# Last stage of a two-layer fp32 network: biases as two-row products, low halves taken from PSUM, first norm's rows on ScalarE, helper blocks between stages dropped

## The chip, the core and the metric

One core of a Trainium2 chip runs the whole program. Its engines are TensorE (PE in the profile; its weight loads are PEld), VectorE (DVE), ScalarE (ACT), GpSimd (POOL) and SyncE (SP, which here only issues DMAs). The metric is the device time of one execution in microseconds, the median of several runs. Every engine works through its own list of instructions in order; semaphores hold one back until another engine has done its part.

## The reference

Two layers, each with an adaptive norm ahead of a token mixer and ahead of a feed-forward part. The change touches the end of the second layer. With `attended` the attention's output, `h` its residual input and `x` the residual stream (4 batches of 1024 tokens, 256 features, 512 hidden), it computes:

```python
r = h + attended @ Wf.T + bf                          # B
on = _ln(r, g2, b2)                                   # first norm of the stage
y = r + relu(on @ Wr1.T + br1) @ Wr2.T + br2          # D, then E
x = x + ga * y
h2 = _layernorm(x) * (1 + cb) + sb                    # second norm of the stage
prev = h2 one token earlier, zero for the first
xr, xk = mu_r * h2 + (1 - mu_r) * prev, mu_k * h2 + (1 - mu_k) * prev
x = x + gb * sigmoid(xr @ W_r.T) * (square(relu(xk @ W_k.T)) @ W_v.T)    # R, K, V
```

## The kernel before

The program is a row of stages: modulation (`mod`), gated attention (`ga`), experts (`moe`), projections (`pj`), attention (`at`) and the last stage, `stage_tail` (`tl`). At the end of a stage's block all five engines meet at a barrier. Between stages stand helper blocks in which only GpSimd works: `clear_semaphores` (its barrier is line 110) sets the semaphores of the stage before to zero, five times, and `start_counters` (barrier at line 99) raises the counters of a stage with loops to one, three times.

An fp32 product is done as three products of a rounded high half and the low half left over (`product3`, lines 123 to 125). So each value that enters a product is written twice: the high half by ScalarE, the low half, value minus high half, by VectorE.

`stage_tail` handles the 4096 tokens as 8 chunks of 512 (4 tiles of 128). Its loop makes 11 turns; in turn `it` the engines work on chunk c0 = it (A and B), c1 = it - 1 (C, D, E), c2 = it - 2 (G and the token mixing) and c3 = it - 3 (R, K, V and the result). The letters are uses of the eight PSUM banks: A turns `attended` into feature rows, C the first norm's rows, G the second norm's rows; the others are the products marked above. Each engine's order is written out by hand, by the order of the calls in the loop at the end of its part; the list `uses` gives each use its bank, and `bank_read` says whose semaphore frees it. In one turn, in order:

- TensorE: A, C, R, K, B, D (four feature tiles), G, E, V.
- ScalarE: high halves of a; `normed` (each half of b twice, the whole value into `tmp`, then the high half); sigmoid and keys of c3; `hat_rows`, the second norm's rows of c2; `expanded` (D's ReLU, again twice); `turned`, `token_before` and `rows_high` of c2.
- VectorE: low halves of a and b, statistics and root of the second norm, low halves of k, `residual` (B plus h), statistics and root of the first norm, low halves of f, then four `mix` and `rows_low` of c2 with `with_residual` (y = E plus r, line 2625) and `product` (V times sigmoid) in between.
- GpSimd: power op of the second norm (line 2316), `bias_x` (x + ga * br2, line 2312), `bias_h` of the next chunk (h + bf, line 2300), power op of the first norm, `hat_rows` of the first norm (line 2322), `middle` (x + ga * y, lines 2341 and 2345), `result` (x + gb * product, lines 2330 and 2334).
- SyncE: loads of h (two slots) and x (four slots), stores of the finished x. The load of x for chunk c3 + 4 waits until the store out of the same slot has landed.

D's bias and the first norm's scale and bias are applied by ScalarE as it reads PSUM.

## Time and profile before

| what | value |
|---|---|
| runs | 3415.21 us, median of 3 (3412.75 to 3416.13) |
| profiled execution | 3414.09 us, its span 3412.3 us |
| busy, whole span | PE 91%, DVE 67%, ACT 39%, POOL 27% |
| last stage | from 3086.84 us to the end |
| mean granted TensorE clock, whole span | 0.947 |

The shares on the page are those of the whole span, in which attention and experts weigh most. The last stage has to be read by itself, in windows and timelines from 3086.84 us on. In a timeline row xN is N instructions merged, from the first's start to the last's end, and the bracket is the idle time ahead of it and what ended it. In a row of groups the number behind the first bar is the busy time, then the mean of one instruction in ns, and behind the second bar the engine's idle time just ahead of these instructions. Matmul durations overlap: what one costs is the spacing of starts.

### The profile page before, as it was taken

To read this page: it belongs to the slowest core of one execution; us is meant where nothing else is said; L and a number is where in the kernel's file an instruction comes from. 1 tells how busy PE (TensorE), PEld (TensorE's weight loads), DVE (VectorE), ACT (ScalarE), POOL (GpSimd) and SP (SyncE) were. 2 spreads that over 40 slices of the span, in tenths; PEclk is the share of its full clock that TensorE was granted. 3 is DMA by queue.
4 is the path that set the end of the run, shared out by engine and by line. 5 is a ranking of instruction groups with operands and counts; after the bars stand their busy time and mean duration, and the time that the engine had idled before them with its cause. 6 is when DMAs were issued, how large, how long until landed. Compare 5 with 4: busy or idle time off the path is not lost. (4 is left out here: it accounts for less than half of the span.)

```text
span 3412.3 us, 54683 instructions
## 1 busy us (share of the span) xinstructions
PE 3089.7 (91%) x18240; PEld 2540.9 (74%) x18240; DVE 2283.4 (67%) x4889; ACT 1322.2 (39%) x1860; POOL 931.6 (27%) x875
## 2 busy tenths in 40 slices
PE   3998875999999999987699999999999999995776
PEld 2777764877787787766388888888888888885776
DVE  4776646687677768648666666666666666644886
ACT  1444424232232223225344444444444444442564
POOL 0111110000000000002034444444444444456774
PEclk6999996999999999987799999999999999997888
DMA  3001005233223223334400000000000000002110
GB/s 118 19 21 36 25 14 183 73 112 95 77 90 107 92 73 111 96 102 143 127 20 19 18 18 17 17 17 18 18 18 18 18 18 18 19 1 62 32 44 25
DMA packets 152496, 183.59 MB, mean 54 GB/s; under 512 B 33173, under 2 KB 96277, under 8 KB 152349
## 3 DMA queue, kind: packets, MB, share of 16 engines
q1 hardware_dynamic: 151628, 181.34, 17.4%
q8 instruction: 79, 1.29, 0.2%
q10 hardware_dynamic: 720, 0.40, 0.1%
q14 instruction: 69, 0.56, 0.1%
HBM read 148.72 MB, written 32.93 MB: 53 GB/s over the span
## 5 line engine op out<-in xcount | busy, mean ns | idle before, releaser
L1982 PEld LDWEIGHTS at_out<-at_values,at_prob 128*128 128x128 f32 x8192 | 1000.2, 192 | 74.9 <-issue 1.8
L1982 PE MATMUL at_out<-at_values,at_prob 128*128 (+1 forms) x8192 | 1015.1, 276 | 0.0
L2049 DVE TENSOR_REDUCE at_half_max<-at_max 128x1 f32<-128x512 f32 x1024 | 659.1, 686 | 407.4 <-PE at_max L1947 401.5
L2024 ACT ACTIVATE at_prob<-at_score 128x1024 f32<-128x1024 f32 x512 | 524.4, 1024 | 724.1 <-PE at_score L1957 722.3
L1135 ACT ACTIVATE moe_hidden<-moe_hidden,moe_b 128x512 f32<-128x512 f32 x320 | 220.3, 691 | 653.8 <-PE moe_hidden L125 595.9
L1947 PE MATMUL at_max<-at_k_stack,at_q_stack 96*128 96x512 bf16 x1024 | 324.9, 386 | 31.8 <-DMA at_k_stack<-parts_dram 19.8
L1913 POOL TENSOR_TENSOR at_product<-at_mixed,at_weight 128x1024 f32<-128x1024 f32 x64 | 123.2, 1924 | 713.4 <-DVE at_weight L2105 713.4
L1957 PE MATMUL at_score<-at_q_stack,at_k_stack 120*128 120x512 bf16 x1024 | 306.7, 380 | 0.4 <-ACT at_prob L2024 0.4
L123 PE MATMUL moe_hidden<-moe_x_t_hi,moe_w_hi 128*128 128x512 f32 x640 | 256.1, 400 | 23.5 <-PEq L932 18.7
L123 PE MATMUL moe_y<-moe_scaled_hi,moe_w_hi 128*128 128x512 f32 x640 | 254.7, 398 | 0.0
L125 PE MATMUL moe_hidden<-moe_x_t_hi,moe_w_lo 128*128 128x512 f32 x640 | 254.6, 398 | 0.0
L125 PE MATMUL moe_y<-moe_scaled_hi,moe_w_lo 128*128 128x512 f32 x640 | 253.6, 396 | 0.0
L124 PE MATMUL moe_hidden<-moe_x_t_lo,moe_w_hi 128*128 128x512 f32 x640 | 253.5, 396 | 0.0
L124 PE MATMUL moe_y<-moe_scaled_lo,moe_w_hi 128*128 128x512 f32 x640 | 252.7, 395 | 0.0
L1328 DVE TENSOR_TENSOR moe_hidden<-moe_hidden,moe_spread 128x512 f32<-128x512 f32 x256 | 176.2, 688 | 92.2 <-ACT moe_hidden L1135 91.0
L1334 DVE TENSOR_TENSOR moe_scaled_lo<-moe_hidden,moe_scaled_hi 128x512 fp32r<-128x512 f32 x320 | 221.7, 693 | 11.0
L1025 POOL TENSOR_TENSOR moe_columns<-moe_columns 128x4 f32<-128x4 f32 x14 | 20.8, 1485 | 750.0 <-DVE moe_columns L1257 596.9
L1332 DVE CAST moe_scaled_hi<-moe_hidden 128x512 fp32r<-128x512 f32 x320 | 136.8, 428 | 113.4 <-PE moe_y L125 103.1
L1957 PEld LDWEIGHTS at_score<-at_q_stack,at_k_stack 120*128 120x128 bf16 x1024 | 98.6, 97 | 95.7 <-issue 2.3
L123 PEld LDWEIGHTS moe_hidden<-moe_x_t_hi,moe_w_hi 128*128 128x128 f32 x640 | 120.7, 189 | 54.4 <-issue 26.4
L1947 PEld LDWEIGHTS at_max<-at_k_stack,at_q_stack 96*128 96x128 bf16 x1024 | 100.7, 99 | 78.5 <-DVE at_half_max L2049 48.9
L1898 POOL TENSOR_TENSOR at_product<-at_mixed,at_score_row 128x1024 f32<-128x1024 f32 x64 | 138.7, 2166 | 72.3 <-ACT at_mixed L2017 63.9
(371 smaller groups left out, 5207.7 us busy)
## 6 DMA issues: line engine op xcount, KB each, us to landing
moe_spread<-expert_weights_dram SPq DMA_DIRECT2D x512, 128.0 KB, 2.9
parts_dram<-pj_parts SPq DMA_DIRECT2D x16, 768.0 KB, 3.5
at_q_stack<-parts_dram SPq DMA_DIRECT2D x384, 32.0 KB, 1.7
at_k_stack<-parts_dram SPq DMA_DIRECT2D x384, 32.0 KB, 1.7
moe_x<-x_ga_dram SPq DMA_DIRECT2D x16, 512.0 KB, 4.5
moe_load_staging<-in_moe_w_dram SPq DMA_DIRECT2D x16, 512.0 KB, 5.0
ga_x_ln<-in_x_dram SPq DMA_DIRECT2D x4, 1024.0 KB, 5.9
ga_x_res<-in_x_dram SPq DMA_DIRECT2D x4, 1024.0 KB, 5.8
```

Of the source, the lines that this page charges most:

```text
L123: pe.matmul(out, w_hi, m_hi, start=first, stop=False)
L124: pe.matmul(out, w_hi, m_lo, start=False, stop=False)
L125: return pe.matmul(out, w_lo, m_hi, start=False, stop=last)
L1135: act.activation(hidden[:, q % 2], hidden_ps[q % 2][:], ACT.Silu, bias=b1[:, q:q + 1]).then_inc(hidden_ready, 1)
L1328: vec.tensor_tensor(hidden[:, q % 2], hidden[:, q % 2], spread[q % RING][:], ALU.mult).then_inc(vec_step, step.one())
L1334: vec.tensor_tensor(scaled[1][:, q % LAG], hidden[:, q % 2], scaled[0][:, q % LAG].bitcast(F32), ALU.subtract).then_inc(scaled_ready, 1)
L1898: pool.tensor_tensor(product[:], mixed[head.half][:, :, 0:V_ALL].rearrange("p t (r d) -> p t r d", d=HEAD_DIM), score_row[:].unsqueeze(1). ...
L1947: pe.matmul(max_ps[half][:], q_stack[head.slot][0:STACK, t * P:(t + 1) * P], k_stack[head.slot][0:STACK, half * 512:(half + 1) * 512], sta ...
L1957: mm = pe.matmul(score_ps[j % 2][:, half * 512:(half + 1) * 512], k_stack[head.slot][0:FULL, j * P:(j + 1) * P], q_stack[head.slot][0:FULL ...
L1982: mm = pe.matmul(bank[:, place:place + V_USED], prob[head.half][:, j, t * P:(t + 1) * P], values[:, b * TILES + j, 0:V_USED], start=(j == ...
L2024: act.activation(prob[scoring.half][:, t], score_ps[t % 2][:], ACT.Exp).then_inc(prob_ready, 1)
L2049: vec.tensor_reduce(half_max[:, t, half:half + 1], max_ps[half][:], X_AXIS, ALU.max).then_inc(max_read, 1)
```

## The change

- Biases: bf, br2 and br1 are added inside the products. A preamble builds two rows of all biases, high and low half (`bias_rows`), with b2 folded through Wr1 into br1; every accumulation of B, D and E begins with a product of these two rows with two rows of ones. `bias_h`, `bias_x` and `gated_bias` go.
- The low halves of b and f and the square of k are computed from the PSUM bank itself; `tmp` and ScalarE's second pass go. The banks of C, D and K are freed by VectorE.
- The first norm's rows move from GpSimd to ScalarE, behind D's ReLU; VectorE computes the shift of both norms.
- Orders: D is split around G and ScalarE's `turned`; V stands ahead of E; on VectorE the two `squares` come together, both `product` earlier and `with_residual` last; on GpSimd `result` comes ahead of `middle`. The wait for x to land moves from `bias_x` (chunk c0) to `middle` (chunk c1).
- Helper blocks: the counters are raised by TensorE at the start of its own part, the semaphores of earlier stages are cleared by GpSimd in its part of the next stage.

```diff
-def start_counters(nc, room):
-    with nc.Block() as block:
-        @block.gpsimd
-        def _(pool):
-            for counter in room.counters:
-                pool.sem_inc(counter, START)
-    numbers = sorted({semaphore.num for semaphore in Room.raised})
+def start_counters(engine, room):
+    for counter in room.counters:
+        engine.sem_inc(counter, START)
+
+
+def retire_semaphores():
+
+    Room.retired += sorted({semaphore.num for semaphore in Room.raised})
     Room.raised.clear()
...
+
+def clear_retired(pool):
...
-                                       ("B", 0, 0, PAIRS), ("D", 1, 0, HT), ("G", 2, 0, KT),
-                                       ("E", 1, 0, PAIRS), ("V", 3, 0, PAIRS)):
+                                       ("B", 0, 0, PAIRS), ("D", 1, 0, HT // 2), ("G", 2, 0, KT),
+                                       ("D", 1, HT // 2, HT), ("V", 3, 0, PAIRS), ("E", 1, 0, PAIRS)):
...
-        bank_read = {"A": a_ready, "B": r_ready, "C": b_hi_ready, "D": f_hi_ready, "E": y_ready,
-                     "G": h_t_ready, "R": sig_ready, "K": relu_ready, "V": product_ready}
+        bank_read = {"A": a_ready, "B": r_ready, "C": b_ready, "D": f_ready, "E": y_ready,
+                     "G": h_t_ready, "R": sig_ready, "K": square_ready, "V": product_ready}
...
-                    part = x[:, c % X_SLOTS]
-                    pool.wait_ge(x_landed[c % X_SLOTS], 16 * (c // X_SLOTS + 1))
-                    pool.tensor_tensor(part, part, over_tiles(gated_bias[:], CT), ALU.add).then_inc(x_biased, 1)
-                def hat_rows(c):
-                    pool.wait_ge(rstd1_ready, c + 1)
-                    wait_last(pool, "C", c - 1)
-                    for t in range(CT):
-                        pool.tensor_scalar(hat1[:, t], r[:, c % 2, t], moments[:, 0, t, 0:1], rstd[:, 0, t:t + 1],
-                                           ALU.subtract, ALU.mult).then_inc(hat1_ready, 1)
...
                 def middle(c):
-                    pool.wait_ge(x_biased, c + 1)
+                    pool.wait_ge(gate_in[c // CHUNKS % 2][0], 16 * (c // CHUNKS // 2 + 1))
+                    pool.wait_ge(x_landed[c % X_SLOTS], 16 * (c // X_SLOTS + 1))
...
-                bias_h(0)
+                clear_retired(pool)
                 for it in range(ALL + DEPTH):
                     c0, c1, c2, c3 = groups(it)
                     if c2 is not None:
                         root(1, c2)
                     if c0 is not None:
-                        bias_x(c0)
-                        if c0 + 1 < ALL:
-                            bias_h(c0 + 1)
                         root(0, c0)
-                        hat_rows(c0)
+                    if c3 is not None:
+                        result(c3)
                     if c1 is not None:
                         middle(c1)
-                    if c3 is not None:
-                        result(c3)
...
                     free(kind, c, m)
+                    if bias_at is not None:
+                        place = bias_at + m * P
+                        pe.matmul(bank(kind, c, m)[:], bias_rows[:, place:place + P], ones[:], start=True, stop=False)
...
+                        out = bank(kind, c, n)[:, i * DIM:(i + 1) * DIM]
+                        if bias_at is not None:
+                            pe.matmul(out, ones[:, 0:P], bias_rows[:, bias_at:bias_at + DIM], start=True, stop=False)
...
+                pe.wait_ge(bias_step, 2)
+                for k in range(KT):
+                    mm = product3(pe, banks[BANKS - 1][0:2, :], cut(b2, slice(None), k), cut(w_r1, slice(None), k),
+                                  k == 0, k == KT - 1)
+                mm.then_inc(bias_full, 1)
...
+                        if c0 == 0:
+                            pe.wait_ge(bias_ready, 1)
...
-                        for m in range(HT):
-                            to_features("D", c1, m, w_r1, b_t)
+                        for m in range(HT // 2):
+                            to_features("D", c1, m, w_r1, b_t, R1_BIAS)
                     if c2 is not None:
                         pe.wait_ge(hat2_ready, CT * (c2 + 1))
                         for k in range(KT):
                             turn("G", c2, k, hat2)
                     if c1 is not None:
-                        pe.wait_ge(f_ready, HT * (c1 + 1))
-                        for n in range(PAIRS):
-                            to_tokens("E", c1, n, f, w_r2, HT)
+                        for m in range(HT // 2, HT):
+                            to_features("D", c1, m, w_r1, b_t, R1_BIAS)
                     if c3 is not None:
                         pe.wait_ge(k_ready, KT * (c3 + 1))
                         for n in range(PAIRS):
                             to_tokens("V", c3, n, k2, w_v, KT)
+                    if c1 is not None:
+                        pe.wait_ge(f_ready, HT * (c1 + 1))
+                        for n in range(PAIRS):
+                            to_tokens("E", c1, n, f, w_r2, HT, R2_BIAS)
...
                         wait_full(act, "C", c, k)
-                        for out in (tmp[:, use % TMP], b_t[0][:, k]):
-                            ins = act.activation(out, bank("C", c, k)[:], ACT.Identity, bias=cols[:, B2 + k:B2 + k + 1],
-                                                 scale=cols[:, G2 + k:G2 + k + 1])
-                        ins.then_inc(b_hi_ready, 1)
+                        act.activation(b_t[0][:, k], bank("C", c, k)[:], ACT.Copy,
+                                       scale=cols[:, G2 + k:G2 + k + 1]).then_inc(b_hi_ready, 1)
...
+                    if m == 0:
+                        wait_last(act, "E", c - 1)
                     wait_full(act, "D", c, m)
-                    for out in (tmp[:, use % TMP], f[0][:, m]):
-                        ins = act.activation(out, bank("D", c, m)[:], ACT.Relu, bias=cols[:, BR1 + m:BR1 + m + 1])
-                    ins.then_inc(f_hi_ready, 1)
+                    act.activation(f[0][:, m], bank("D", c, m)[:], ACT.Relu).then_inc(f_hi_ready, 1)
...
+                def hat_rows(norm, c):
+                    act.wait_ge(shift_ready[norm], c + 1)
+                    wait_last(act, "CG"[norm], c - 1)
+                    rows, hat, done = ((r[:, c % 2], hat1, hat1_ready), (x[:, c % X_SLOTS], hat2, hat2_ready))[norm]
                     for t in range(CT):
-                        act.activation(hat2[:, t], x[:, c % X_SLOTS, t], ACT.Identity, bias=shift2[:, t:t + 1],
-                                       scale=rstd[:, 1, t:t + 1]).then_inc(hat2_ready, 1)
+                        act.activation(hat[:, t], rows[:, t], ACT.Identity, bias=shift[:, norm, t:t + 1],
+                                       scale=rstd[:, norm, t:t + 1]).then_inc(done, 1)
...
                     if c2 is not None:
-                        hat_rows(c2)
+                        hat_rows(1, c2)
                     if c1 is not None:
-                        for m in range(HT):
+                        for m in range(HT // 2):
                             expanded(c1, m)
                     if c2 is not None:
                         turned(c2)
+                    if c1 is not None:
+                        for m in range(HT // 2, HT):
+                            expanded(c1, m)
+                    if c0 is not None:
+                        hat_rows(0, c0)
+                    if c2 is not None:
                         token_before(c2, 0)
...
+                vec.wait_ge(bias_full, 1)
+                vec.tensor_tensor(bias[:, R1_BIAS:], banks[BANKS - 1][0:2, :], bias[:, R1_BIAS:], ALU.add).then_inc(bias_step, 1)
+                vec.wait_ge(bias_step, 5)
+                vec.tensor_copy(bias_hi, bias[:]).then_inc(bias_step, 1)
+                vec.wait_ge(bias_step, 6)
+                vec.tensor_tensor(bias_low, bias[:], bias_hi.bitcast(F32), ALU.subtract).then_inc(bias_step, 1)
+                vec.wait_ge(bias_step, 7)
+                vec.tensor_scalar(bias_low, bias_low, ident[0:2, 1:2], None, ALU.mult).then_inc(bias_step, 1)
+                vec.wait_ge(bias_step, 8)
+                vec.scalar_tensor_tensor(bias_rows[:], bias_hi.bitcast(F32), ident[0:2, 0:1], bias_low,
+                                         ALU.mult, ALU.add).then_inc(bias_ready, 1)
...
                 def f_low(c, m):
-                    low(f, (slice(None), m), tmp[:, (c * (KT + HT) + KT + m) % TMP], f_hi_ready, HT * c + m, f_ready)
+                    vec.wait_ge(f_hi_ready, HT * c + m + 1)
+                    vec.scalar_tensor_tensor(f[1][:, m], bank("D", c, m)[:], 0.0, f[0][:, m].bitcast(F32),
+                                             ALU.max, ALU.subtract).then_inc(f_ready, 1)
...
+                def squares(c):
+                    vec.wait_ge(k_ready, KT * c)
+                    for m in range(KT):
+                        vec.wait_ge(relu_ready, c * KT + m + 1)
+                        vec.scalar_tensor_tensor(square[:, m], bank("K", c, m)[:], 0.0, relu[:, m],
+                                                 ALU.max, ALU.mult).then_inc(square_ready, 1)
...
-                    vec.wait_ge(h_biased, c + 1)
+                    vec.wait_ge(h_in[c % 2], 16 * (c // 2 + 1))
...
                     if c3 is not None:
-                        key_low(c3, 0)
+                        squares(c3)
                     if c2 is not None:
-                        deviation2(c2)
+                        deviation(1, c2)
                     if c3 is not None:
-                        key_low(c3, 1)
+                        for m in range(KT):
+                            key_low(c3, m)
...
+                    if c3 is not None:
+                        product(c3, 0)
                     if c2 is not None:
                         mix(c2, 0)
+                    if c3 is not None:
+                        product(c3, 1)
...
```

How the instructions stand now, at the three places that matter most. First GpSimd in one full turn, before: bias adds for x and h, the power op and rows of the first norm, then middle (`tl_y`, `tl_x`) and result (`tl_sig`, `tl_x`).

```order
L2312 TENSOR_TENSOR tl_x<-tl_x,tl_gated_bias 128x1024
L2300 TENSOR_TENSOR tl_h<-tl_h,tw_f_bias 128x1024
L2316 TENSOR_TENSOR tl_rstd<-tl_var,tl_power 128x4
L2322 TENSOR_SCALAR tl_hat<-tl_r,tl_moments,tl_rstd 128x256 x4
L2341 TENSOR_TENSOR tl_y<-tl_y,tl_gates 128x512
L2345 TENSOR_TENSOR tl_x<-tl_x,tl_y 128x512
L2341 TENSOR_TENSOR tl_y<-tl_y,tl_gates 128x512
L2345 TENSOR_TENSOR tl_x<-tl_x,tl_y 128x512
L2330 TENSOR_TENSOR tl_sig<-tl_sig,tl_gates 128x512
L2334 TENSOR_TENSOR tl_x<-tl_x,tl_sig 128x512
L2330 TENSOR_TENSOR tl_sig<-tl_sig,tl_gates 128x512
```

And of the changed kernel:

```order
L2310 TENSOR_TENSOR tl_rstd<-tl_var,tl_power 128x4 x2
L2317 TENSOR_TENSOR tl_sig<-tl_sig,tl_gates 128x512
L2321 TENSOR_TENSOR tl_x<-tl_x,tl_sig 128x512
L2317 TENSOR_TENSOR tl_sig<-tl_sig,tl_gates 128x512
L2321 TENSOR_TENSOR tl_x<-tl_x,tl_sig 128x512
L2329 TENSOR_TENSOR tl_y<-tl_y,tl_gates 128x512
L2333 TENSOR_TENSOR tl_x<-tl_x,tl_y 128x512
L2329 TENSOR_TENSOR tl_y<-tl_y,tl_gates 128x512
L2333 TENSOR_TENSOR tl_x<-tl_x,tl_y 128x512
```

Both bias adds and the norm rows are gone from the list, the two power ops follow each other, and result stands ahead of middle.

TensorE between D, G and E, before: the last product of D (`tl_b_t`), the turning of the second norm's rows (`tl_hat2`), then E (`tl_f`).

```order
L125 MATMUL tl_bank3<-tl_b_t_hi,tw_r1_lo 128x512
L2376 MATMUL tl_bank4<-tw_ident,tl_hat2 128x128 x4
L2376 MATMUL tl_bank5<-tw_ident,tl_hat2 128x128 x4
L123 MATMUL tl_bank6<-tw_r2_hi,tl_f_hi 128x256
L124 MATMUL tl_bank6<-tw_r2_lo,tl_f_hi 128x256
L125 MATMUL tl_bank6<-tw_r2_hi,tl_f_lo 128x256
```

Changed, the same place, and the later seam between V (`tl_k2`) and E:

```order
L125 MATMUL tl_bank1<-tl_b_t_hi,tw_r1_lo 128x512
L2360 MATMUL tl_bank2<-tw_ident,tl_hat2 128x128 x4
L2360 MATMUL tl_bank3<-tw_ident,tl_hat2 128x128 x4
L2368 MATMUL tl_bank4<-tl_ones,tl_bias_rows 128x512
L123 MATMUL tl_bank4<-tl_b_t_hi,tw_r1_hi 128x512
L124 MATMUL tl_bank4<-tl_b_t_lo,tw_r1_hi 128x512
L125 MATMUL tl_bank4<-tl_b_t_hi,tw_r1_lo 128x512
```

```order
L124 MATMUL tl_bank7<-tw_v_lo,tl_k2_hi 128x256
L125 MATMUL tl_bank7<-tw_v_hi,tl_k2_lo 128x256
L2380 MATMUL tl_bank0<-tl_bias_rows,tl_ones 128x256
L123 MATMUL tl_bank0<-tw_r2_hi,tl_f_hi 128x256
L124 MATMUL tl_bank0<-tw_r2_lo,tl_f_hi 128x256
```

Half of D now follows G, E follows V instead of G, and D and E begin with a two-row product of `bias_rows` and `ones`.

VectorE at the end of a turn, before: mixes (`tl_mixed`) and low halves of the mixed rows, y between them, the gate products (`tl_sig`) late.

```order
L2632 SCALAR_TENSOR_TENSOR tl_mixed<-tl_h_t,tw_cols,tl_before 128x512
L2625 TENSOR_TENSOR tl_y<-tl_bank,tl_r 128x512
L2632 SCALAR_TENSOR_TENSOR tl_mixed<-tl_h_t,tw_cols,tl_before 128x512
L2554 TENSOR_TENSOR tl_a_rows_lo<-tl_mixed,tl_a_rows_hi 128x512
L2625 TENSOR_TENSOR tl_y<-tl_bank,tl_r 128x512
L2632 SCALAR_TENSOR_TENSOR tl_mixed<-tl_h_t,tw_cols,tl_before 128x512
L2554 TENSOR_TENSOR tl_a_rows_lo<-tl_mixed,tl_a_rows_hi 128x512
L2619 TENSOR_TENSOR tl_sig<-tl_bank,tl_sig 128x512
L2632 SCALAR_TENSOR_TENSOR tl_mixed<-tl_h_t,tw_cols,tl_before 128x512
L2554 TENSOR_TENSOR tl_b_rows_lo<-tl_mixed,tl_b_rows_hi 128x512
L2619 TENSOR_TENSOR tl_sig<-tl_bank,tl_sig 128x512
L2554 TENSOR_TENSOR tl_b_rows_lo<-tl_mixed,tl_b_rows_hi 128x512
```

Changed:

```order
L2630 TENSOR_TENSOR tl_sig<-tl_bank,tl_sig 128x512
L2643 SCALAR_TENSOR_TENSOR tl_mixed<-tl_h_t,tw_cols,tl_before 128x512
L2630 TENSOR_TENSOR tl_sig<-tl_bank,tl_sig 128x512
L2643 SCALAR_TENSOR_TENSOR tl_mixed<-tl_h_t,tw_cols,tl_before 128x512
L2564 TENSOR_TENSOR tl_a_rows_lo<-tl_mixed,tl_a_rows_hi 128x512
L2643 SCALAR_TENSOR_TENSOR tl_mixed<-tl_h_t,tw_cols,tl_before 128x512
L2564 TENSOR_TENSOR tl_a_rows_lo<-tl_mixed,tl_a_rows_hi 128x512
L2643 SCALAR_TENSOR_TENSOR tl_mixed<-tl_h_t,tw_cols,tl_before 128x512
L2564 TENSOR_TENSOR tl_b_rows_lo<-tl_mixed,tl_b_rows_hi 128x512
L2636 TENSOR_TENSOR tl_y<-tl_bank,tl_r 128x512
L2564 TENSOR_TENSOR tl_b_rows_lo<-tl_mixed,tl_b_rows_hi 128x512
L2636 TENSOR_TENSOR tl_y<-tl_bank,tl_r 128x512
```

The gate products moved up beside the first two mixes, and both y stand at the end, the last instruction of the turn among them.

## Rows read from the trace of the kernel before

**Rows 1.** Stretches: us, PE, PEld, DVE, ACT, POOL busy, PEclk, DMA, GB/s.

```profile
3086.84:3156.02 69.18, 45.52 (x246) 41.22 (x247) 36.31 (x87) 24.39 (x40) 43.40 (x31) 0.75 0.25 76
3156.02:3362.26 206.24, 162.13 (x1028) 147.85 (x1028) 169.20 (x306) 120.42 (x203) 140.56 (x86) 0.88 0.11 34
3362.26:3412.30 50.04, 30.15 (x170) 26.82 (x169) 28.99 (x45) 17.60 (x30) 25.19 (x17) 0.82 0.09 32
```

**Rows 2.** Chain of waits, one turn; start us, us, what.

```profile
3129.22 1.30 POOL tl_y L2341
...
3261.19 0.70 DVE tl_y L2625
...
3275.69 3.43 DMA out_dram<-tl_x
3279.14 3.77 DMA tl_x<-x_moe_dram
3283.04 2.39 POOL tl_x L2312
3285.43 2.30 POOL tl_h L2300
...
3296.47 0.70 DVE tl_y L2625
```

**Rows 3.** GpSimd groups, last stage; xcount | busy us, mean ns | idle before.

```profile
L2322 POOL TENSOR_SCALAR tl_hat<-tl_r,tl_moments,tl_rstd 128x256 f32<-128x256 f32 x32 | 44.6, 1405 | 10.0 <-DVE tl_scratch L2590 10.0
...
L2341 POOL TENSOR_TENSOR tl_y<-tl_y,tl_gates 128x512 f32<-128x512 f32 x16 | 26.4, 1650 | 25.5 <-DVE tl_y L2625 25.4
...
L2316 POOL TENSOR_TENSOR tl_rstd<-tl_var,tl_power 128x4 f32<-128x4 f32 x16 | 20.7, 1291 | 37.4 <-DVE tl_var L2576 37.0
```

**Rows 4.** TensorE timeline; start us, us, engine, line, op, out<-in.

```profile
3113.27 0.39 PE L124 MATMUL tl_bank<-tl_b_t_lo,tw_r_hi 128*128 128x512 f32 x1
3113.50 0.40 PE L125 MATMUL tl_bank<-tl_b_t_hi,tw_r_lo 128*128 128x512 f32 x1
...
3255.67 0.58 PE L123 MATMUL tl_bank<-tw_r_hi,tl_f_hi 128*128 128x256 f32 x1 [6.60 <-DVE tl_f_lo L2554]
...
3264.05 0.28 PE L123 MATMUL tl_bank<-tw_v_hi,tl_k_hi 128*128 128x256 f32 x1
...
3266.89 1.04 PE L2376 MATMUL tl_bank<-tw_ident,attended 128*128 128x128 f32 x8
```

**Rows 5.** VectorE groups, last stage, shapes apart.

```profile
L2632 DVE SCALAR_TENSOR_TENSOR tl_mixed<-tl_h_t,tw_cols,tl_before 128x512 f32<-128x512 f32 x32 | 30.2, 947 | 8.1 <-ACT tl_before L2510 7.9
L2554 DVE TENSOR_TENSOR tl_a_rows_lo<-tl_mixed,tl_a_rows_hi 128x512 fp32r<-128x512 f32 x16 | 26.3, 1643 | 0.1
...
L2554 DVE TENSOR_TENSOR tl_b_rows_lo<-tl_mixed,tl_b_rows_hi 128x512 fp32r<-128x512 f32 x16 | 21.9, 1370 | 0.1
...
L2625 DVE TENSOR_TENSOR tl_y<-tl_bank,tl_r 128x512 f32<-128x512 f32 x16 | 11.0, 688 | 34.4 <-PE tl_bank L125 34.4
```

**Rows 6.** VectorE timeline, the same turn.

```profile
3254.33 1.29 DVE L2554 TENSOR_TENSOR tl_f_lo<-tl_tmp,tl_f_hi 128x512 fp32r<-128x512 f32 x2
...
3272.64 1.27 DVE L2554 TENSOR_TENSOR tl_a_t_lo<-tl_bank,tl_a_t_hi 128x512 fp32r<-128x512 f32 x2
...
3276.14 1.39 DVE L2571 BATCH_NORM_STATS2 tl_stats<-tl_x 128x6 f32<-128x256 f32 x4
```

**Rows 7.** ScalarE timeline, the same turn.

```profile
3252.45 1.37 ACT L2510 ACTIVATE tl_before<-tl_h_t,tl_rest 128x512 f32<-128x512 f32 x2
...
3281.20 2.08 ACT L2493 ACTIVATE tl_hat<-tl_x,tl_shift,tl_rstd 128x256 f32<-128x256 f32 x4 [2.11 <-DVE tl_shift L2596]
```

**Rows 8.** Waits of the SyncE queue: us in total, times, longest us.

```profile
SPq L99 <- PEq L99: 7.8, 3, 3.2
...
SPq L110 <- PEq L110: 2.3, 5, 0.6
```

**Rows 9.** TensorE timeline at the end of the first stage.

```profile
31.89 2.69 PE L276 MATMUL mod_cols_ps<-mod_ident,mod_mod 4*128 4x4 f32 x24 [11.27 <-DVE mod_sign L304]
```

More of the change, by code:

```diff
@@ L70 @@
 class Room:
-    raised = []
+    raised, retired = [], []
     def __init__(self, nc, ctx, name):
@@ L84, in sem @@
         semaphore = self.ctx.enter_context(self.nc.semaphore(f"{self.name}_{name}"))
+        assert semaphore.num not in Room.retired
         Room.raised.append(semaphore)
@@ L95, in pair @@
         return self.sb(name + "_hi", shape, F32R), self.sb(name + "_lo", shape, F32R)
-def start_counters(nc, room):
-    with nc.Block() as block:
-        @block.gpsimd
-        def _(pool):
-            for counter in room.counters:
-                pool.sem_inc(counter, START)
-def clear_semaphores(nc):
-    numbers = sorted({semaphore.num for semaphore in Room.raised})
-    Room.raised.clear()
-    with nc.Block() as block:
-        @block.gpsimd
-        def _(pool):
-            start = 0
-            for n in range(1, len(numbers) + 1):
-                if n == len(numbers) or numbers[n] != numbers[n - 1] + 1:
-                    pool.sem_clear(range(numbers[start], numbers[n - 1] + 1))
-                    start = n
+def start_counters(engine, room):
[3 more added lines that the diff above has]
+    Room.retired += sorted({semaphore.num for semaphore in Room.raised})
+    Room.raised.clear()
+def clear_retired(pool):
+    numbers, start = sorted(Room.retired), 0
+    Room.retired.clear()
+    for n in range(1, len(numbers) + 1):
+        if n == len(numbers) or numbers[n] != numbers[n - 1] + 1:
+            pool.sem_clear(range(numbers[start], numbers[n - 1] + 1))
+            start = n
 def product3(pe, out, weights, moving, first, last):
@@ L434, in shared_free @@
                 pe.wait_ge(y_biased[0], at(trip, CT, u - Y0 + 1))
-        start_counters(nc, room)
         with nc.Block() as block:
@@ L503, in _ @@
             def _(pe):
+                start_counters(pe, room)
                 def project(batch, c, trip):
@@ L922, in chunks @@
             end()
-        start_counters(nc, room)
         for first_block in (True, False):
@@ L1031, in _ @@
                 def _(pe):
+                    if first_block:
+                        start_counters(pe, room)
                     def turn(c, slot):
@@ L1837, in max_work @@
             return (head, tile) if head else None
-        start_counters(nc, room)
         with nc.Block() as block:
@@ L1930, in _ @@
             def _(pe):
+                start_counters(pe, room)
                 pe.wait_ge(constants, 1)
@@ L2184, in stage_tail @@
         f, k2 = room.pair("f", [P, HT, CHUNK]), room.pair("k2", [P, KT, CHUNK])
-        tmp = sb("tmp", [P, TMP, CHUNK])
+        b2 = room.pair("b2", [P, KT, 2])
+        bias, bias_rows, ones = w.bias, sb("bias_rows", [2, BIASES], F32R), sb("ones", [2, CHUNK], F32R)
         y = sb("y", [P, 2, 2, DIM])
@@ L2188, in stage_tail @@
         before, mixed = sb("before", [P, 2, CHUNK]), sb("mixed", [P, 2, CHUNK])
-        relu, square = sb("relu", [P, 2, CHUNK]), sb("square", [P, CHUNK])
+        relu, square = sb("relu", [P, KT, CHUNK]), sb("square", [P, KT, CHUNK])
+        bias_hi, bias_low = (part[0:2, 0:2].rearrange("p a n -> p (a n)") for part in (f[0], mixed))
+        one = square[0:2, 0]
         sig = sb("sig", [P, CT, DIM])
         gates = sb("gates", [P, 2, 2, DIM])
-        gated_bias = sb("gated_bias", [P, DIM])
         stats, moments = sb("stats", [P, 2, CT, 6]), sb("moments", [P, 2, CT, 2])
         var, rstd, scratch = sb("var", [P, 2, CT]), sb("rstd", [P, 2, CT]), sb("scratch", [P, 2, CT])
-        shift2, power = sb("shift2", [P, CT]), sb("power", [P, CT])
+        shift, power = sb("shift", [P, 2, CT]), sb("power", [P, CT])
         banks = [room.ps(f"bank{n}", [P, 512]) for n in range(BANKS)]
@@ L2548, in _ @@
                 ins.then_inc(rest_ready, 1)
+                b2_now = cols[:, B2:B2 + KT].unsqueeze(2).to_broadcast([P, KT, 2])
+                vec.tensor_copy(b2[0][:], b2_now).then_inc(bias_step, 1)
+                vec.wait_ge(bias_step, 1)
+                vec.tensor_tensor(b2[1][:], b2_now, b2[0][:].bitcast(F32), ALU.subtract).then_inc(bias_step, 1)
+                vec.memset(one, 1.0).then_inc(bias_step, 1)
+                vec.wait_ge(bias_step, 3)
+                vec.tensor_copy(ones[:], one).then_inc(bias_step, 1)
+                vec.wait_ge(bias_full, 1)
[9 more added lines that the diff above has]
+                                         ALU.mult, ALU.add).then_inc(bias_ready, 1)
                 step = Steps(vec, vec_step)
@@ L2661, in _ @@
                     if c0 is not None:
-                        deviation1(c0)
+                        deviation(0, c0)
                     if c1 is not None:
@@ L2665, in _ @@
                             f_low(c1, m)
+                    if c3 is not None:
+                        product(c3, 0)
                     if c2 is not None:
                         mix(c2, 0)
+                    if c3 is not None:
+                        product(c3, 1)
+                    if c2 is not None:
+                        mix(c2, 1)
+                        rows_low(c2, 0)
+                        mix(c2, 2)
+                        rows_low(c2, 1)
+                        mix(c2, 3)
+                        rows_low(c2, 2)
                     if c1 is not None:
@@ L2670, in _ @@
                     if c2 is not None:
[L2671 to L2672 removed]
+                        rows_low(c2, 3)
                     if c1 is not None:
                         with_residual(c1, 1)
[L2675 to L2686 removed]
 def network(nc, x, c_t, wmod0, wmod1, ga_hidden, ga_qk, ga_out, ga_ln_cols, ga_v_bias, ga_gate_bias, ga_b_out,
             ga_qk_cols, moe_w1, moe_sw1, moe_w2, moe_sw2, router_w, router_b, moe_b1_cols, moe_sb2_cols, moe_b2,
[L2691 removed]
+            WqT, WkT, WvT, WqvT, qk_cols, bqv, bv, Ws, bs, WfT, Wr1T, Wr2T, W_rT, W_kT, W_vT, bf, br1, br2, tail_cols, out):
     def scratch(name, shape, dt=F32):
```

131 lines of the change are left out of this document (44 added, 87 removed).

## The prediction, made before the changed kernel was run

> **What bounds the kernel now.** I read the windows of the last stage first: it takes 69.18 us to the first y of its third turn, 206.24 for six turns, 50.04 for the end, and in the six turns no engine is full: TensorE 162, VectorE 169, GpSimd 141 us, at a mean granted clock of 0.88 [rows 1]. So a ring of waits sets a turn of 34.4 us (206.24 / 6), not an engine. The chain of waits names the ring [rows 2]. From y at 3261.19 GpSimd gates and adds eight times, the finished chunk goes out (3.43), the next x comes into the same slot (3.77), GpSimd adds the folded bias to x (2.39) and to h (2.30), and the next y stands at 3296.47. The load of x is on the ring only because the bias add of chunk c asks for it in c's first turn. A second leg lies beside it: TensorE idles 6.60 us before E, and its 48 products then take 8.38 us (3255.67 to 3264.05) where V's 24 directly behind take 2.84 [rows 4]; the engine had just been idle, and most of E runs at 1.2 GHz instead of 2.4. Last, the waits of the SyncE queue show what the helper blocks cost: 7.8 us in three counter blocks, 2.3 in five clearing blocks [rows 8].
>
> **Helper blocks.** All engines stand at these barriers, and the next stage begins with loads that SyncE issues behind them, so 7.8 + 2.3 = 10.1 us are on the path. The clears move to GpSimd and the counter raises to TensorE, both at a stage's start, where each waits for loads anyway; without that cover the raises would come back, at most the 7.8. Term: -10.1, bounds -2.3 and -10.1.
>
> **Off GpSimd.** The two bias adds (2.39 + 2.30) and four rows of the first norm (4 x 1.405 [rows 3]) go, 10.3 us a turn. Two power ops (1.29 each, [rows 3]) and eight gate ops at 1.65 stay: 16 us, no bound. Its order is now result before middle, so what middle waits for (y) no longer holds result back. The wait for x moves to middle, one turn later: store and load, 7.2 us together, get a turn's room and cost nothing; SyncE's order is unchanged.
>
> **On TensorE.** Twelve two-row products a turn, 8 of 256 and 4 of 512 columns. The trace has none; the nearest are 24 products over four rows, 2.69 us or 0.11 each [rows 9], and the full ones at 0.118 (2.84 / 24) and 0.23 (3113.27 to 3113.50) [rows 4]. I take the latter, since they have these columns: 8 x 0.118 + 4 x 0.23 = 1.9 us; bounds 12 x 0.11 = 1.3, and 3.8 at half the clock. The old products are B, R, V 8.5, E 5.7, K 2.8, D 5.5, three turnings 3.1 (1.04 each): 25.6, so 27.5 a turn at the full clock.
>
> **On ScalarE and VectorE.** ScalarE had 20 us a turn (120.42 / 6); it drops six whole-value copies, at 0.65 like a token-before copy, and gains one set of norm rows (2.08, [rows 7]): some 18 us, no bound. VectorE's low halves of b and f and the squares now read PSUM, for which y (0.688) and a pair of a-halves (1.27) are the rows [rows 5, 6]; even a pair of f-halves takes 1.29 when undisturbed [rows 6]. Whole-turn effect: about -3 us on VectorE, bounds 0 and -5. PSUM banks are given back by VectorE instead of ScalarE; the next user is eight uses away and two of the three wait for that half anyway: nothing.
>
> **One turn, walked.** Zero is the end of the first y. GpSimd gates both pairs: 1.65 + 1.6 beside VectorE's low half, then 1.3 + 1.3 alone [rows 2, 3], with hand-offs 6.05. VectorE meanwhile does a low half 1.7, y 0.7, two a-halves and two b-halves 2.5, half the statistics; the other half, aggregation and variance end at 7.4 (statistics 1.39 for four, [rows 6]). Two squares 1.3 hide most of the power op; deviation, five small operations of some 0.2 each: 9.75. ScalarE writes the second norm's rows, 2.08 and a hand-off: 11.95. G: 13.1. Second half of D, 12 + 2 products of 0.23: 16.4. ReLU 0.7: 17.15. Only then does ScalarE, in order, write the first norm's rows (2.08: 19.2) and the token-before copy (0.65, [rows 7]: 19.85). VectorE had its low halves, residual, statistics and the first gate product done by 18.5 and waits. From 19.9: four mixes at 0.95, a gate product 0.68, three low halves at 1.5 (mean of 1.643 and 1.370, [rows 5]), y 0.69, less about 0.08 of overlap at each seam: 9.2. The turn closes at 29.1. TensorE: K at 1.85, B, D's first half to 11.2, G, D, V to 19.1, E to 25.2. V now covers the low halves of f, so its idle pieces are under 1 us. Five turns of 29.1 and the sixth, which has no first norm any more, 27.5: 173, against 206.24. Term: -33.2.
>
> **Start and end.** The preamble puts six 512-column products (2.8 at half clock) and then four VectorE operations of 1024 elements in line before B. No row has two partitions; a mix of 512 takes 0.95, so 1024 takes 1.3 to 1.9, four 5.2 to 7.6; I take the low end, because GpSimd is idle. B then starts at 10.1, statistics and norm rows end at 22.0. The next two pieces cost 21.8 and 23.2 by the same prices (no copies, rows on ScalarE, E nearly at once). Sum 67.0 against 69.18: -2.2, bounds +3 and -6. End: the walk to the low halves 24.2, K and squares to 31.8, V 3.7, product 0.7, two GpSimd ops and hand-offs 3.8, last store 3.4: 43.4 against 50.04, since result no longer waits behind middle: -6.7, bounds -2 and -9.
>
> **Sum.** 10.1 + 33.2 + 2.2 + 6.7 = 52.2. The profiled execution took 3414.09 (span 3412.3): 3361.9. The median shown, 3415.21, is 1.1 above it; I forecast 3363.
>
> **Two rules weighed.** Low halves from two SBUF operands take 1.643 and 1.370 beside GpSimd, y from PSUM and SBUF 0.688 [rows 5]. The Trainium skill (SBUF — State Buffer, Who interferes with whom) says the same in general: a VectorE instruction with two SBUF inputs contends with a GpSimd one that reads SBUF, one blocks fully; with one SBUF input it does not. It speaks against part of this change, since result's four operations now lie wholly beside mixes and low halves; the rival on collisions below is this case. Second, E ran slow behind 6.60 us of idleness [rows 4]; the Trainium skill (TensorE: Matmul & The Clock Gate, HAM oscillation — how this bites in real kernels) says idle stretches throttle the array and evenly busy ones keep it fast. By that rule E comes back to 5.7; if it does not, the rival on the clock holds.
>
> **Rivals.** (1) The forecast, TensorE and VectorE both nearly full: 3363, own range 3350 to 3371; chance 0.60. (2) Collisions: every mix and low half waits out a GpSimd op of 1.65; four mixes at 1.65 + 0.3 and the low halves at 1.65 make VectorE's run 12.6 instead of 9.2, six turns +20: 3383. For it: the 1.643 means; against: GpSimd has 6.6 us of result in that run, not 12. 0.15. (3) The clock: TensorE keeps idling before E, half of each turn's E at 1.2 GHz, +2.7, and the new products double, +1.9 less 1.5 of slack: six turns +19: 3382. For it: the 0.88; against: no gap over 1 us in the walk. 0.12. (4) The ring only changes its name: VectorE, at 169 of 206 us, takes the freed time for waits on ScalarE, and only the helper blocks pay: 3405. 0.06. (5) Slower: the two-row products cut TensorE's stream so that it stays at the low clock through the whole stage. At 27.5 a turn of work the gain outside the turns, 10.1 + 2.2 + 6.7 = 19, is used up once a turn takes 34.4 + 19 / 6 = 37.6, that is when over (37.6 - 27.5) / 27.5 = 37% of the work runs at half speed; all of it, 55 a turn, gives 3415 - 19 + 6 x 20.6 = 3520. Against: 0.88 is granted even with the idling. 0.03. (6) A turn at TensorE's bare 27.5 with both ends better: 3348. 0.04.
>
> **How the numbers follow.** 3350 to 3386 takes in cases 1, 2, 3 and some of what lies just outside: about 0.86. This kernel's measurements tell about 0.2%, 7 us, from no change. Cases 1, 2, 3, 6 and most of 4 are faster by more: 0.94; a rest of 4: 0.03; case 5: 0.03.
>
> **What would show it.** Stage starts 0.1 us behind the last barrier, counter and clear blocks gone; the first y's of turns 29 us apart; no DMA of x in the chain of waits; E's 52 products in about 6 us, granted clock above 0.95 in the turns; a wait of VectorE for the token-before copy of about 1.4 us a turn, which is the new last wait. Wrong, if VectorE's low halves of b and f still show 1.2 us and more, if TensorE idles over 3 us before E, or if a GpSimd wait for x shows up again in middle.

## The result

The changed kernel takes 3397.09 us, the median of 5 runs (3390.78 to 3400.84), against 3415.21: a ratio of 0.9945, 95% interval 0.993 to 0.996. It is faster by 18 us, 0.5%, where the prediction said 52 us; its range, 3350 to 3386, does not hold the time. The profiled execution took 3392.39 us, with a span of 3390.4.

### The profile page after: what moved, and what is told of

The parts are those of the page before. It is cut to its first block and busy times, and to the rows that moved or that the text cites. A ratio compares the mean times of both kernels' runs of the same rounds, so it can differ in the third digit from the quotient of the medians.

```text
span 3390.4 us, 54694 instructions
## 1 busy us (share of the span) xinstructions
PE 3131.4 (92%) x18342; PEld 2549.7 (75%) x18342; DVE 2250.4 (66%) x4898; ACT 1309.6 (39%) x1844; POOL 831.4 (25%) x823
```

## The profile after

The windows of the last stage, cut at the same events as in [rows 1] (start of the stage, end of the first y of the third turn, six turns, end); us, then busy PE, PEld, DVE, ACT, POOL, then the granted clock, DMA share, GB/s:

```profile
3071.58:3152.57 80.99, 66.99 (x297) 49.96 (x298) 39.32 (x102) 24.63 (x44) 9.33 (x10) 0.78 0.21 65
3152.57:3344.12 191.55, 189.36 (x1130) 155.21 (x1129) 143.17 (x308) 109.45 (x187) 81.47 (x59) 0.98 0.13 39
3344.12:3390.40 46.28, 23.34 (x120) 21.13 (x118) 20.15 (x37) 15.91 (x26) 17.95 (x13) 0.75 0.07 23
```

What the reader is to see: TensorE is busy 189.36 of 191.55 us in the turns, where it was 162.13 of 206.24. The ring of waits is gone and one engine is full. In the turns the clock is not the reason: 0.98 over the six turns, and 1.00 in every window of the steady ones. VectorE fell from 234.5 to 202.7 us over the stage and GpSimd from 209.2 to 108.8 (sums of the columns here and in [rows 1]), rather more than forecast. So the work was taken off as planned, and TensorE has more of it than the plan knew. Against [rows 1] the parts came out so:

| part, profiled executions | before | forecast | after | off the forecast |
|---|---|---|---|---|
| up to the last stage | 3086.84 | 3076.7 | 3071.58 | -5.2 |
| start | 69.18 | 67.0 | 80.99 | +14.0 |
| six turns | 206.24 | 173 | 191.55 | +18.5 |
| end | 50.04 | 43.4 | 46.28 | +2.9 |

Now the timeline of TensorE in a steady turn, around a bias product of E and around one of D; start, us, engine, line, op, out<-in, rows\*columns of the weights, shape of the moving side:

```profile
3214.04 0.28 PE L124 MATMUL tl_bank<-tw_r_lo,tl_f_hi 128*128 128x256 f32 x1
3214.16 0.28 PE L125 MATMUL tl_bank<-tw_r_hi,tl_f_lo 128*128 128x256 f32 x1
3214.37 0.38 PE L2380 MATMUL tl_bank<-tl_bias_rows,tl_ones 2*128 2x256 f32 x1
3214.68 0.38 PE L123 MATMUL tl_bank<-tw_r_hi,tl_f_hi 128*128 128x256 f32 x1
3214.90 0.28 PE L124 MATMUL tl_bank<-tw_r_lo,tl_f_hi 128*128 128x256 f32 x1
...
3230.22 0.40 PE L125 MATMUL tl_bank<-tl_b_t_hi,tw_r_lo 128*128 128x512 f32 x1
3230.55 0.49 PE L2368 MATMUL tl_bank<-tl_ones,tl_bias_rows 2*128 2x512 f32 x1
3230.97 0.50 PE L123 MATMUL tl_bank<-tl_b_t_hi,tw_r_hi 128*128 128x512 f32 x1
3231.30 0.39 PE L124 MATMUL tl_bank<-tl_b_t_lo,tw_r_hi 128*128 128x512 f32 x1
```

Full products of 256 columns start 0.12 us apart, as in [rows 4]. From the last one ahead of the two-row product (3214.16) to the second behind it (3214.90) there are 0.74 us, three spacings that should take 0.36. The spacings are 0.21, 0.31 and 0.22 us: the short product and the full one behind it make TensorE 0.38 us later in all, and the product itself adds its 0.12: 0.50 us instead of 0.118. With 512 columns the same stretch takes 1.08 (3230.22 to 3231.30) instead of 0.69, and the product costs 0.62 instead of 0.23. Eight and four of them make 8 x 0.50 + 4 x 0.62 = 6.5 us a turn where 1.9 was forecast. No engine is shown as idle in this: the wait lies inside the spacing, and a busy share of 99% hides it.

At the lower of the clock's two levels, 1.2 GHz, the gap is longer. These timeline rows are from B of the first turn, where full products are 0.21 apart (granted clock 0.50 from 3081.0 to 3089.2):

```profile
3082.72 0.41 PE L125 MATMUL tl_bank<-tw_f_hi,tl_a_t_lo 128*128 128x256 f32 x1
3083.07 0.58 PE L2380 MATMUL tl_bank<-tl_bias_rows,tl_ones 2*128 2x256 f32 x1
3083.57 0.58 PE L123 MATMUL tl_bank<-tw_f_hi,tl_a_t_hi 128*128 128x256 f32 x1
3083.95 0.41 PE L124 MATMUL tl_bank<-tw_f_lo,tl_a_t_hi 128*128 128x256 f32 x1
```

1.23 us for three spacings of 0.21: 0.59 of waiting for each product, and the stage starts at that clock.

## The experiments

**The theory (A).** TensorE waits when the number of rows changes between one product and the next, once on the way into the short product and once on the way out; 4.6 us a turn come from that. Rivals: the extra product costs it whatever its rows (its weight load, the opening of a new sum; rival B), fewer rows are slower by themselves, or another engine would hold the turn at 31.75 us anyway (rival C). The Trainium skill (TensorEngine Tiling (Array Packing), Key Properties) says that a change of the tiling mode, not just of the tile, drains TensorE. It gives no price, and the profile does not name a mode, so the runs vary the rows.

**All 128 rows.** Weights and ones keep their values in two rows and get zeros and ones below, so the sums stay. The edit is a size (the rows of `bias` are loaded to all partitions, and the columns of the identity that picked two rows pick them out of 128):

```diff
-        self.bias = sb("bias", [2, 2 * DIM + hidden])
+        self.bias = sb("bias", [P, 2 * DIM + hidden])
...
-        bias, bias_rows, ones = w.bias, sb("bias_rows", [2, BIASES], F32R), sb("ones", [2, CHUNK], F32R)
+        bias, bias_rows, ones = w.bias, sb("bias_rows", [P, BIASES], F32R), sb("ones", [P, CHUNK], F32R)
```

> The changed kernel with the bias products over all 128 rows (rows 2 to 127 of weights and ones hold zeros and ones, so the sums are the same). Theory A, a product over two rows between products over 128 makes TensorE wait twice, once before it and once behind: a 256-column bias product then costs 0.12 us instead of 0.50 and a 512-column one 0.23 instead of 0.62, TensorE's work in a turn falls from 31.75 us to about 27.1, and the turn is set by the walk of the prediction, about 29 us; six turns 16 us shorter, the start some 6 us shorter (its bias products run at the low clock): about 3375 us. Rival B, it is the extra product itself (its weight load, the opening of a new sum) that costs 0.4 us: the turn stays 31.75 us, 3397 us. Rival C, the turn would be 31.75 without it too, as another engine is full as well: spacing falls, TensorE idles 4.6 us a turn, 3391 us.

Measured: 3359.38 us, ratio 0.9836 to before (0.9822 to 0.9849). Its windows, cut at the same events:

```profile
3074.84:3141.59 66.75, 51.10 (x310) 45.09 (x311) 39.22 (x102) 24.91 (x46) 9.31 (x10) 0.87 0.25 79
3141.59:3310.84 169.25, 162.50 (x1123) 149.91 (x1122) 141.91 (x308) 107.36 (x188) 81.64 (x59) 0.98 0.14 44
3310.84:3357.40 46.56, 22.42 (x114) 20.35 (x112) 19.91 (x37) 15.70 (x26) 17.60 (x13) 0.72 0.07 23
```

And its TensorE timeline in a steady turn, at the passage from V to E:

```profile
3244.16 0.28 PE L125 MATMUL tl_bank<-tw_v_hi,tl_k_lo 128*128 128x256 f32 x1
3244.28 0.28 PE L2380 MATMUL tl_bank<-tl_bias_rows,tl_ones 128*128 128x256 f32 x1
3244.40 0.28 PE L123 MATMUL tl_bank<-tw_r_hi,tl_f_hi 128*128 128x256 f32 x1
3244.51 0.28 PE L124 MATMUL tl_bank<-tw_r_lo,tl_f_hi 128*128 128x256 f32 x1
```

The gaps are gone, 0.12 throughout. The products are as many as before and have the same columns: rival B is out, and so is rival C, since the turn falls with the gaps. The turn is 27.7 us, and the start takes 66.75 us where the forecast had 67.0. The span of the profiled execution is 54.9 us under that of before; the prediction's sum was 52.2. That the two come so close is in part luck: the turns are 3.8 us shorter than forecast, the end 3.2 us longer.

The start gains more than expected of this run, 14 instead of 6 us, and there the clock has a part. These windows, in the columns of the ones above, begin with the first turning C. In the changed kernel, up to the rise of the clock:

```profile
3096.31:3114.30 17.99, 17.99 (x51) 12.62 (x51) 6.72 (x16) 3.36 (x6) 1.01 (x1) 0.50 0.11 30
```

In the 128-row kernel, up to the rise of the clock and on to the end of the first y:

```profile
3096.95:3102.70 5.75, 5.75 (x26) 5.51 (x27) 3.27 (x5) 2.29 (x4) 0.00 (x0) 0.50 0.01 3
3102.80:3116.05 13.25, 11.84 (x73) 10.34 (x73) 6.75 (x21) 4.36 (x8) 1.01 (x1) 1.00 0.13 40
```

Both begin at the lower level with TensorE shown busy throughout, but with two-row products the clock stays there for 18 us, with full rows for 6. The runs over 64 and 96 rows below stay there for 14 and 6 us. From C to the end of the first y the changed kernel takes 27.9 us, the 128-row kernel 19.1, so 8.8 of the 14.2 us lie here. Ten short products at 0.38 us make 3.8 of them; the other 5 us are an estimate of what the lower clock took, which no run tried by itself.

**64 and 96 rows.** The same edit with 64 and with 96 rows in place of the P = 128.

> The same over 64 rows. Theory A, any change of the number of rows costs the wait: the products around a bias product stay 0.2 us further apart on either side and the turn stays 31.7 us. Rival, the cost grows as rows get fewer (a short product is read or loaded worse): it lies between, a turn near 30 us.

Measured: 3389.62 us in one run, turns of 31.82 us (first y's at 3216.90 and 3248.72). Its TensorE timeline at the same place:

```profile
3240.10 0.28 PE L125 MATMUL tl_bank<-tw_v_hi,tl_k_lo 128*128 128x256 f32 x1
3240.31 0.38 PE L2380 MATMUL tl_bank<-tl_bias_rows,tl_ones 64*128 64x256 f32 x1
3240.62 0.39 PE L123 MATMUL tl_bank<-tw_r_hi,tl_f_hi 128*128 128x256 f32 x1
3240.84 0.28 PE L124 MATMUL tl_bank<-tw_r_lo,tl_f_hi 128*128 128x256 f32 x1
```

The spacings are those of two rows to the hundredth: 64 rows cost what 2 do.

> The bias products over 96 rows. Theory A refined: 64 rows paid the same waits as 2, and the attention stage sets products over 96, 120 and 128 rows side by side with no gap between them; so the waits come only where a product over 64 rows or fewer stands beside one over more. Then 96 rows pay nothing: the products follow at 0.12 and 0.23 us, the turn is that of 128 rows, 27.7 us, the time about 3359 us. Rival, any row count other than 128 pays: gaps of 0.2 us on either side, turn 31.8 us, 3390 us.

Measured: 3358.40 us in one run, turns of 27.69 us (first y's at 3224.17 and 3251.86), and the TensorE timeline at the passage from K to B:

```profile
3228.98 0.39 PE L125 MATMUL tl_bank<-tl_b_rows_hi,tw_k_lo 128*128 128x512 f32 x1
3229.21 0.28 PE L2380 MATMUL tl_bank<-tl_bias_rows,tl_ones 96*128 96x256 f32 x1
3229.33 0.28 PE L123 MATMUL tl_bank<-tw_f_hi,tl_a_t_hi 128*128 128x256 f32 x1
```

No gap. The attention stage of the changed kernel, whose products are bf16, says the same in its TensorE timeline (x2 and x7 merge equal products): two products over 96 rows, 0.44 us later two over 120, and 0.43 us later those over 128, so 0.22 us for each of 512 columns and no gap.

```profile
2004.44 0.60 PE L1954 MATMUL at_max<-at_k_stack,at_q_stack 96*128 96x512 bf16 x2
2004.88 0.59 PE L1964 MATMUL at_score<-at_q_stack,at_k_stack 120*128 120x512 bf16 x2
2005.31 0.94 PE L1989 MATMUL at_out<-at_values,at_prob 128*128 x7
```

So 2 and 64 rows pay beside 128, and 96 and 120 do not: the step lies between 64 and 96, and the theory holds for a change across it, not for every change of rows. The Trainium skill (TensorEngine Tiling (Array Packing), Available Configurations) lists modes of 128, 64 and 32 rows; a step there agrees with that, but no run shows a mode.

**Two short products side by side.** In each half of D both bias products are issued first, then the twelve full ones.

```diff
+                        feature_biases("D", c1, range(HT // 2), R1_BIAS)
                         for m in range(HT // 2):
                             to_features("D", c1, m, w_r1, b_t, R1_BIAS)
```

> The changed kernel with the two-row products of each half of D side by side: bias, bias, then the twelve full products of both tiles. Theory A (the change of rows costs, not the product): the second bias product follows the first after 0.23 us, one pair of waits per half instead of two, TensorE 0.8 us a turn shorter, turn 31.0 us. Rival B (each product costs): 0.43 us and more between the two, turn 31.75 us.

Measured: 3388.39 us in one run, turns of 30.90 us (first y's at 3217.76 and 3248.66). Its TensorE timeline at D's first half:

```profile
3229.31 0.73 PE L2368 MATMUL tl_bank<-tl_ones,tl_bias_rows 2*128 2x512 f32 x2
3229.97 0.50 PE L123 MATMUL tl_bank<-tl_b_t_hi,tw_r_hi 128*128 128x512 f32 x1
3230.31 0.39 PE L124 MATMUL tl_bank<-tl_b_t_lo,tw_r_hi 128*128 128x512 f32 x1
```

From the first short product to the next full one there are 0.66 us; with a wait between the two it would be 0.84 (twice the 0.42 that one takes in the changed kernel, 3230.55 to 3230.97), without one 0.23 + 0.42 = 0.65. The turn is 0.85 us shorter, where two pairs of gaps make 0.78. What costs is the change, not the product.

**Without the biases.** All twelve bias products are left out of B, D and E, so the result lacks the biases; the cut shows B.

```diff
-                            to_tokens("B", c0, n, a_t, w_f, KT, F_BIAS)
+                            to_tokens("B", c0, n, a_t, w_f, KT)
```

> The changed kernel without its three biases in B, D and E (they are left out of the result), all else as it is. Theory A (the change of rows was the whole excess, and behind it stands the walk): TensorE's work 25.2 us a turn, the turn falls from the 27.68 us of the 128-row kernel by the two 512-column products of D's second half, 2 x 0.23, to about 27.2 us; TensorE idles 2 us a turn. Rival, TensorE sets the turn of the 128-row kernel: the turn falls by all the columns left out, 1.9 us, to 25.8 us.

Measured: 3346.76 us in one run; turns of 27.26 us (first y's at 3186.91 and 3214.17), TensorE idle 1.8 us of each. Theory A expected 27.2: with full rows the walk sets the turn, and TensorE's work lies 0.4 us under it (27.24 of 27.68).

**The helper blocks alone.** The kernel before, with `start_counters` in TensorE's part and `clear_retired` in GpSimd's, and nothing else.

> The kernel before with nothing changed but the helper blocks: counters raised on TensorE and semaphores cleared on GpSimd at a stage's start, the last stage as it was. By the prediction's term 10.1 us less: 3405 us, a ratio of 0.997. Rival, what the changed kernel's trace shows, the last stage beginning 15.3 us earlier, comes from the blocks alone: 3400 us, 0.9955. Second rival, the raises and clears only move: 3413 us.

Measured: 3402.42 us, ratio 0.9962 (0.9948 to 0.9976), so 13 us less, 8 to 18. In its profile the last stage begins 12.0 us earlier (3074.86) and takes 325.5 us, as before. In ten profiles of kernels that share the stages ahead of it it began between 3070.3 and 3080.0, so the 15.3 us of the changed kernel's profile lie within the spread around 12.

**Two edits on the 128-row kernel.** In the start VectorE made all bias rows ahead of A's low halves, and B waited for both. Here the rows of B and E come first, then A's low halves, then those of D, and TensorE does A ahead of the six products for D's bias:

```diff
+                bias_part(0, R1_BIAS, 4)
...
+                a_low(0)
+                vec.wait_ge(bias_full, 1)
...
+                bias_part(R1_BIAS, BIASES, 8)
```

> The 128-row kernel with the start of the last stage in another order: the bias rows of B and E are made first, A is turned ahead of the six products for D's bias, VectorE takes A's low halves before the rows of D's bias. Theory A: B begins 5.2 us after the stage instead of 9.4, nothing else of the start is in the way, so 4 us less than the 128-row kernel: 3355 us. Rival: the six products beside A and the low clock hold TensorE, and B only starts 1 to 2 us sooner: 3358 us.

Measured: 3354.15 us, ratio 0.9813 (0.98 to 0.9827). B begins 5.4 us into the stage instead of 9.4, the start takes 61.7 us instead of 66.75. The intervals of the two kernels overlap slightly (0.9822 to 0.9849 with 128 rows alone); the 5 us of the start are the same size as the 5.2 us between the medians.

The other edit puts two token-before copies ahead of the first norm's rows:

```diff
+                        token_before(c2, 0)
+                        token_before(c2, 1)
...
                         hat_rows(0, c0)
...
-                        token_before(c2, 0)
```

> The 128-row kernel with two token-before copies ahead of the first norm's rows on ScalarE. Theory A: the rows (2.07 us) leave the chain, one copy more (0.65) and a later high half (0.7) stand in it, so the walk loses up to 1.4 us and TensorE's 27.1 us then set the turn: 27.68 to about 27.1, six turns 3.5 us less, 3356 us. Rival: the rows, now later, delay the turning C and with it D, and the turn stays or grows by up to 0.7 us: 3359 to 3364 us.

Measured: 3357.93 us, ratio 0.9826 (0.9813 to 0.984), which this measurement cannot tell from the 128-row kernel. The turn is 27.48 us, 0.2 shorter where 0.6 was expected. TensorE is busy 82.31 of 83.00 us, so its own work leaves hardly more to gain.

> Both edits, early bias rows and copies first, on the 128-row kernel. If they are independent the two gains add: 4 + 3.5 us, 3352 us. Rival: one of them takes nothing, 3355 us or more.

Measured: 3351.63 us (3345.85 to 3354.12), ratio 0.9802 (0.9789 to 0.9815). This is the fastest version that keeps its biases, 45 us under the changed kernel and 65 under the one before; its start takes 60.0 us, its six turns 168.9 (169.25 with 128 rows alone). The time is the 3352 us expected of both gains together, but its interval overlaps that of the early rows alone, so it does not show that the copies gave anything.

## Why the prediction was wrong

**The step that failed** is the price of the two-row products: "8 x 0.118 + 4 x 0.23 = 1.9 us; bounds 1.3 ... and 3.8 at half the clock". They take 6.5 us a turn at the full clock, outside both ends. Both rows behind it, the full products of [rows 4] and the 24 four-row products of [rows 9], stand in runs of equal row count, so neither has a short product beside a full one. The excess, twelve times 0.38, makes 4.6 us a turn. Without it TensorE's work is 27.2 us (108.95 us busy in four turns of the 128-row kernel), 0.3 under the forecast and 0.4 under the walk's 27.7; with it TensorE has 31.75 and sets the turn. The six turns are 22.3 us longer for it than in the 128-row kernel (191.55 against 169.25), the start 14.2 (80.99 against 66.75), there in part through the clock.

**The turns, otherwise.** The walk had the right chain and came out 1.4 us too long. This is the chain of the 128-row kernel over one turn, from y to y; start, us, engine, tile, line:

```profile
3197.54 0.61 DVE tl_y L2636
3198.31 1.60 POOL tl_y L2329
3199.98 1.29 POOL tl_x L2333
...
3203.93 0.76 DVE tl_stats L2585 x2
...
3205.22 1.29 DVE tl_square L2611 x2
...
3207.94 1.58 ACT tl_hat L2479 x3
3209.57 1.09 PE tl_bank L2360 x8
3210.66 0.23 PE tl_bank L2368
...
3214.42 2.07 ACT tl_hat L2479 x4
3216.49 0.62 ACT tl_before L2496
...
3219.75 1.72 DVE tl_a_rows_lo L2564
3221.56 1.60 DVE tl_mixed L2643
...
3225.21 0.61 DVE tl_y L2636
```

What the reader is to see: every station of the prediction is there in its order: middle, statistics, squares beside the power op, the second norm's rows, G, D's second half, the first norm's rows, the token-before copy, mixes, y. Counted from the end of y (3198.14) the copy is done at 19.0 us (forecast 19.85) and the turn closes at 27.7 (forecast 29.1). In the changed kernel TensorE hands over B, G and D so late that the copy is done 23.0 us after y.

**What was to show it.** Of the signs named, these hold in the changed kernel: no DMA of x in the chain; a clock over 0.95 in the turns; low halves of f (0.69 us) and of b (0.74) without collisions; a wait for the token-before copy of 1.1 us a turn (forecast 1.4). The two that fail name the cause: turns of 31.75 us instead of 29, and E's 52 products in 7.8 us (3240.32 to 3248.13) instead of 6. None of the three signs of being wrong came; none of them was about the new products. The VectorE groups of the changed kernel over the six turns, as in [rows 5]:

```profile
L2643 DVE SCALAR_TENSOR_TENSOR tl_mixed<-tl_h_t,tw_cols,tl_before 128x512 f32<-128x512 f32 x24 | 26.2, 1090 | 6.7 <-ACT tl_before L2496 5.4
L2578 DVE SCALAR_TENSOR_TENSOR tl_f_lo<-tl_bank,tl_f_hi 128x512 fp32r<-128x512 f32 x24 | 16.5, 691 | 27.3 <-ACT tl_f_hi L2456 26.9
L2564 DVE TENSOR_TENSOR tl_a_rows_lo<-tl_mixed,tl_a_rows_hi 128x512 fp32r<-128x512 f32 x12 | 15.8, 1318 | 0.0
L2564 DVE TENSOR_TENSOR tl_b_rows_lo<-tl_mixed,tl_b_rows_hi 128x512 fp32r<-128x512 f32 x13 | 8.9, 682 | 0.0
```

**Helper blocks**: right in kind, 13 us instead of 10.1, with 10.1 inside the interval of 8 to 18, so whether more was saved than the two sums of SyncE's waits stays open.

**Start**: 66.75 us with full rows against 67.0. B begins at 9.4 us (forecast 10.1), and the first norm's rows end at 22.1 (forecast 22.0), so these prices hold. **End**: 46.3 and 46.6 us against 43.4. In the 128-row kernel G takes 1.97 us there (1.04 in [rows 4] for the same turning) and V's products are 0.21 apart: the last turns run at a granted clock of 0.72, and the walk had them at the full clock.

**The rivals.** Case (1), the forecast, and case (6) both fell with the price of the two-row products. Collisions (2) came, but stayed small: beside GpSimd's result a mix takes 1.60 and a low half 1.72 us in the chain above, where the same take 0.75 and 0.69 once GpSimd is idle. GpSimd is done before b's low halves (682 ns), and the run from the copy to y takes 8.7 us, against a forecast of 9.2 and 12.6 in that case. The clock (3) is out by the 1.00 granted in the steady turns, and so is the slower case (5) as a whole. Case (5) named the right place, the two-row products. Its mechanism, a stream so cut that the clock stays low, shows in the start, 18 us instead of 6, but not in the turns, for which it was priced. That only the blocks pay (4) is out by the run of the blocks alone, 3402 us against 3397 here and 3359 with full rows. None of the cases had a cost at the change of rows itself.

## What to carry to other kernels

A price is good only beside the neighbours that its row had: a new shape between old ones brings a seam, and the seam needs a row or a bound of its own, above all on the engine that the change itself fills. A bias folded into a product is cheap if it uses the rows of its neighbours: here zeros in 126 rows saved 38 us. When an engine is shown busy throughout, compare the spacing of its instructions with that of a plain run before calling it full.

## What was not expected of the hardware

- A product over 2 or 64 rows between products over 128 makes TensorE wait 0.38 us in all at a granted clock of 1.00, and over 2 rows 0.59 us at the low clock; over 96 rows it waits not at all.
- With these short products TensorE stayed at the low clock for 18 us (2 rows) and 14 us (64 rows) at the start of the stage while it was shown busy throughout; over 96 and 128 rows it was 6 us.
- A change in the number of columns of the weights showed no such gap: the preamble's products with two columns follow each other at the low clock's 0.43 us for 512 columns, and the turning of A, with 128, follows the last of them after the same 0.43:

```profile
3073.85 0.63 PE L124 MATMUL tl_bank<-tw_r_lo,tl_b_hi 128*2 128x512 f32 x1
3074.27 0.63 PE L125 MATMUL tl_bank<-tw_r_hi,tl_b_lo 128*2 128x512 f32 x1
3074.70 1.91 PE L2360 MATMUL tl_bank<-tw_ident,attended 128*128 128x128 f32 x8
```
